# A graph network's edge sweep: another order of the pipeline's steps on TensorE and VectorE

**Profile.** How to read it: one execution, slowest core, us unless ns; L and a number is a source line. 1 busy time by engine, 2 the same in 40 slices (tenths; PEclk the granted TensorE clock), 3 DMA queues, 4 the chain that set the end, 5 groups by cost and what they waited for, 6 DMA issues and landing times. The chain is left out here.

```text
span 1127.2 us, 22676 instructions
## 1 busy us (share of the span) xinstructions
PE 939.6 (83%) x5515; PEld 606.2 (54%) x5516; DVE 864.7 (77%) x2260; ACT 473.3 (42%) x1431; POOL 739.9 (66%) x776
## 2 busy tenths in 40 slices
PE   4666779519999999687389999999999999999863
PEld 1133323205555554377367776677777767777543
DVE  7875554317787777686289998999999999999767
ACT  3344444203223333166245555555555555555420
POOL 5777777757777777000467877777877778787510
PEclk9676888759999999699689999999999999999996
DMA  9645566647777777112778888888888888888402
GB/s 340 253 190 201 227 234 237 237 142 213 215 211 213 213 213 204 24 49 82 238 228 259 260 260 247 253 257 258 253 256 257 248 251 260 256 262 258 140 1 94
DMA packets 130320, 239.33 MB, mean 212 GB/s; under 512 B 58068, under 2 KB 70906, under 8 KB 130140
## 3 DMA queue, kind: packets, MB, share of 16 engines
q0 software_dynamic: 39840, 164.07, 43.5%
q1 hardware_dynamic: 90044, 74.39, 23.4%
q10 hardware_dynamic: 384, 0.28, 0.1%
HBM read 184.55 MB, written 54.12 MB: 212 GB/s over the span
## 5 line engine op out<-in xcount | busy, mean ns | idle before, releaser
L888 PE MATMUL ps<-ring,aw 128*128 128x512 f32 x332 | 189.2, 658 | 19.4 <-DVE aw L836 12.8
L1250 POOL DMA_INDIRECT ring<-tab_d,ed x166 | 162.0, 976 | 64.6 <-issue 26.0
L805 POOL DMA_INDIRECT ring<-xt_d,ed x166 | 158.5, 955 | 59.7 <-issue 39.3
L1292 PE MATMUL ps<-oh,mm_sb 128*128 128x128 f32 x1328 | 186.1, 284 | 4.8 <-DVE acc L1420 4.8
L483 POOL DMA_INDIRECT slots_d<-stage,stage_pos x157 | 156.7, 998 | 47.9 <-issue 45.1
L1292 PEld LDWEIGHTS ps<-oh,mm_sb 128*128 128x128 f32 x1328 | 168.3, 193 | 21.1 <-issue 13.7
L1260 POOL TENSOR_TENSOR dot<-ring,ed 128x768 f32<-128x768 f32 x83 | 122.2, 1473 | 72.6 <-issue 51.1
L1346 ACT ACTIVATE ohs<-oh,ed 128x128 f32<-128x128 f32 x498 | 161.3, 388 | 2.1 <-DVE oh L1443 2.1
L1294 PE MATMUL ps<-ohs,mm_sb 128*128 128x384 f32 x332 | 135.5, 490 | 0.0
L596 PE MATMUL ps<-wf,x 32*128 32x512 f32 x320 | 71.9, 832 | 48.9 <-ACT stage L525 35.2
L889 PEld LDWEIGHTS ps<-ring,aw 128*128 128x128 f32 x332 | 65.0, 196 | 83.7 <-issue 83.7
(11 more groups left out here) (234 smaller groups left out, 1794.4 us busy)
## 6 DMA issues: line engine op xcount, KB each, us to landing
ef<-slots_d SPq DMA_DIRECT2D x83, 512.0 KB, 4.6
ilb<-f_d SPq DMA_DIRECT2D x83, 128.0 KB, 4.0
tab_d<-tabrow SPq DMA_DIRECT2D x5, 896.0 KB, 3.6
ed<-slots_d SPq DMA_DIRECT2D x166, 8.0 KB, 3.5
ring<-xt_d,ed POOLq DMA_INDIRECT x166, 3.8
ring<-tab_d,ed POOLq DMA_INDIRECT x166, 4.9
xt_d<-x SPq DMA_DIRECT2D x10, 257.0 KB, 3.3
out<-outrow SPq DMA_DIRECT2D x5, 512.0 KB, 2.8
```

Of the source, the lines that this page charges most:

```text
L805: gp.indirect_dma_start(xg[:, c, k, :], None, xt_d[:, :], bass.IndirectOffsetOnAxis(ap=ed[:, c, k, JD:JD + 1].bitcast(I32), axis=0))\
L888: pe.matmul(ps[:, 2 * u, :], aw[:, r, k, :], xg[:, c, k, 0:D], start=(alone or k == 0), stop=(alone or k == 1))
L1250: gp.indirect_dma_start(xj[:, r, k, :], None, tab_d[:, :], bass.IndirectOffsetOnAxis(ap=ed[:, c, k, JD:JD + 1].bitcast(I32), axis=0))\
L1292: pe.matmul(psA[:, P * m:P * m + P], mm_sb[:, u, k, P * m:P * m + P], oh[:, u, k, :], start=((alone or k == 0) and m == 0), stop=False)
```

**Old kernel.**

- median of 3 runs: 1128.93 us (1127.88 to 1133.19)
- the profiled execution's own time: 1128.93 us
- its span in the profile: 1127.2 us
- busy, whole span: PE, PEld, DVE: 939.6, 606.2, 864.7 us
- busy, whole span: ACT, POOL: 473.3, 739.9 us
- busy from 800 to 900 us: PE, PEld, DVE: 98.56, 71.83, 94.10 us
- busy from 800 to 900 us: ACT, POOL: 53.02, 77.88 us
- granted TensorE clock from 800 to 900 us: 1.00
- one hand-over: end of the softplus (L1388), start of the weight load of `factors` (L1333): 853.28 us, 853.52 us

**Task.**

```python
p0, p1 = split_irreps(irrep_linear(x, W_pre0, b_pre0, W_pre1))
ip1 = einsum('eum,eum->eu', p1[edge_dst], p1[edge_src]) / 3.0
s0 = concatenate([p0[edge_dst], p0[edge_dst], ip1], axis=-1)
...
w = ssp(edge_attr @ W_f1) @ W_f2 * (ssp(s0 @ W_s1) @ W_s2)      # ssp: softplus - log 2
w1, w2, w3, w4 = split(w, 4, axis=-1)
x0e, x1e = split_irreps(x[edge_src])
out0 = w1 * x0e * sh0[:, None] + w4 * (einsum('eum,em->eu', x1e, sh1) / sqrt(3.0))
out1 = w2[:, :, None] * x0e[:, :, None] * sh1[:, None, :] + w3[:, :, None] * x1e * sh0[:, None, None]
out = segment_sum(merge_irreps(out0, out1), edge_dst, num_segments=1250)
```

**Patch.** In the list of TensorE's steps, `sources` moves from behind `inner` to behind `sums(1)`, just ahead of `factors`. In VectorE's list, `products` moves from behind `messages` to the very end, behind `accumulate`. The lags of all steps, their instructions, their waits and the buffers stay as they are.

```diff
--- before.py
+++ after.py
@@ -1332,7 +1332,7 @@
                         rows = slice(HID * q, HID * q + HID)
                         mm = pe.matmul(psS[:, q, :], hs[rows, u, :], ws2[rows, :], start=True, stop=True)
                     mm.then_inc(f_ready, 1)
-                pipelined(pe, (2, inner), (1, sources), (4, sums(0)), (2, hidden), (4, sums(1)), (2, factors), ring=U)
+                pipelined(pe, (2, inner), (4, sums(0)), (2, hidden), (4, sums(1)), (1, sources), (2, factors), ring=U)
 
             @block.scalar
             def _(act):
@@ -1449,8 +1449,8 @@
                     v.wait_ge(ilb_in[c], n * 16)
                     after(v, hid_ready, g - 1)
                     v.tensor_scalar(ohT[:, u, :], ilb[:, c, :], pcol[:, 0:1], None, ALU.is_equal).then_inc(ohT_ready, 1)
-                pipelined(v, (3, one_hot), (3, weights), (4, accumulate_first), (4, target), (3, messages), (1, products), (2, softplus),
-                          (0, turned_one_hot), (4, accumulate), ring=U)
+                pipelined(v, (3, one_hot), (3, weights), (4, accumulate_first), (4, target), (3, messages), (2, softplus), (0, turned_one_hot), (4, accumulate),
+                          (1, products), ring=U)
```

**Estimate beforehand.** A closed chain through sources, products and the next inner was to bound the second sweep's turn at about 6.6 us against 6.19; 0.4 us times 83 turns, some 33 us, gave 1162 us, range 1142 to 1186 us.

**Outcome.** The edit cost 1.0% of the run time.

The kernel takes 1140.75 us after the change (median of 5 runs, 1139.82 to 1142.59), against 1128.93 us before (now 5 runs, 1127.13 to 1133.19). The ratio is 1.010, with a 95% interval of 1.0077 to 1.0125: slower by 1%, 11.8 us, about a third of what was forecast. The profiled execution took 1142.07 us, with a span of 1140.3 us; before, the span was 1127.2 us.

What follows compares the result with a forecast made beforehand.

Steps and rivals of the forecast that it cites:

- The chain's length: Second edge sweep: closed chain inner, both sums, hidden, sources, products, plus two hand-overs; 6.36 us and 0.1 to 0.4 more a turn.
- The upper bound of 0.24 us: Each of the chain's two hand-overs, into products and into the next inner, was estimated at 0.05 to 0.24 us.
- VectorE's other work fits under it: Second sweep: VectorE's steps other than products fit within the chain's turn of about 6.6 us.
- The extrapolation to 83 turns: Second sweep: 0.4 us more a turn, times 83 turns, gives some 33 us.
- The gather's wait: VectorE's wait for gathered rows at products, 26.4 us in all before, disappears, since it comes earlier than the new wait.
- The case against: Softplus and gather waits go, matmuls hand over faster; VectorE's roughly 5.95 us bounds a turn: 1109 us; chance of faster 0.08.
- The condition on TensorE's clock: Should TensorE's granted clock, 1.00 before, fall with the new gaps, the kernel takes more than 1162 us.

**Why the prediction was right in its direction and wrong in its size.**

**The main cause, and it was foreseen.** In the second sweep over the edges each turn takes every engine once through its list of steps. The change closes this turn into a chain that is longer than any engine's work. `products` (L1383), a multiplication, is VectorE's last step, and `inner` (L1277), TensorE's first, needs its result. `products` itself needs `sources` (L1321), which now comes behind nearly all that TensorE does in a turn, the two `sums` (L1292, L1294) and `hidden` (L1306). The turn went from 6.19 to 6.52 us in mid-sweep, TensorE's busy time fell from 294.33 to 279.81 us of 300, and it waited 43.8 us for `products` ahead of `inner`. The 77 turns in the middle of the sweep became 23.8 us longer. The forecast named this chain, this wait and its place. What failed is the size: 0.4 us a turn times 83 turns, 33 us, where the turn grew by 0.31 us in 77 turns and the other six did not grow, and the kernel by 11.8 us.

**The chain's length was set too high.** The forecast made it 6.36 us of work and 0.1 to 0.4 us for two hand-overs, about 6.6 us. The work came out at 6.39 us, though not term by term: `inner` took 0.71 us instead of 0.63, and sums(1) and `sources` 1.35 and 1.16 us instead of 1.63 and 0.93, which nearly cancel. The hand-overs measured 0.06 us (`sources` to `products`) and 0.05 us (`products` to `inner`), which gives the 6.50 us read. The upper bound of 0.24 us for one had come from a single gap between the end of the softplus and the weight load of `factors` in the kernel before. That gap was no hand-over: by the modelled ends TensorE was busy with sums(1) until 0.31 us behind the softplus. In 29 of the 48 turns between 700 and 1000 us of that same profile the gap was 0.05 or 0.06 us; it was 0.23 to 0.25 us in 12, and in all 12 sums(1) ended 0.30 to 0.32 us behind the softplus. With TensorE's new list alone, where TensorE stood idle at that point, it was 0.05 us. A gap between two engines is a hand-over only if the second one was idle in it, and one turn is not enough to read it from.

**"VectorE's other work fits under it" was wrong, though by chance it cost nothing.** A second chain, from sums(1) through `accumulate` (L1420), VectorE's step just ahead of `products`, ends at the same moment. With two of the four matmuls of `sources` left out of the changed kernel the turn stayed at 6.52 us; with `products` moved ahead of `accumulate` it was 6.55 us; with both it was 6.22 us (one run). So the loss has two causes of which each suffices. The trace had a sign of it: `products` starts exactly when VectorE is through with `accumulate`, 0.61 us behind its start, with no idle time. The Trainium skill (Perfetto Trace Analysis, Summary: the profiler window per engine type) says that the profiler only estimates the end of a matmul, and reports VectorE's at the write acknowledgement. A tie within 0.06 us between the two can't be judged by such ends, and here it took the runs.

**The extrapolation to 83 turns was wrong.** The forecast multiplied 0.4 us by all 83 turns, 33 us. In the profile the difference was 0.31 us over the 77 turns of the middle, 23.8 us, and the sweep's ends went the other way.

The last three turns, whose groups have two blocks, fell from 28.4 to 24.4 us. VectorE waits for sums(0) there, and `sources` no longer runs ahead of it: in turns at a granted clock of 1.00 that wait was 2.33 us before and 1.09 us after. The same order that lengthens the steady turn shortens these, but by less than 4.0 us. The first fell from 9.40 to 8.47 us, both at a clock of 1.00. The second took 10.36 us before at 0.84; with half of the gather left out, in the old order and at 1.00, it took 8.96 us, and after the change 8.10 us. Of the third only 8.67 us at 0.80 and 7.83 us at 1.00 are known. So about 1.8 us come from the order at the same clock, and 2.2 us stand where the clocks differ. Whether the old order itself brings the lower clock was not tested. The clock was 0.80 to 0.82 in the last of these turns in all three kernels with TensorE's old list, and 1.00 in four of the five with the new one. Ahead of `factors` TensorE stood idle for 2.13 us just before the clock fell, against 0.56 us after the change, but with half of the gather left out it stood idle there for 2.52 us and kept 1.00 through the next turn.

The first two turns fell by 3.4 us; the granted clock was 0.57 from 564 to 572 us in the profile before and 1.00 there after, so that this can't be booked to the change. The sweep's first step on VectorE, ahead of which all code is the same, came 4.4 us sooner, and the first softplus 3.3 us.

**The sum, from 33 us to 11.8 us.** The steady part was 9.4 us too high (0.09 us a turn over 77 turns, and 0.4 us for each of six turns that are not steady); 7.4 us came back at the sweep's ends, about 1.8 of them by the new order at the same clock; 3.3 us lay ahead of the first softplus; the profiles differ by 13.1 us where the medians differ by 11.8. The range, 1142 to 1186 us, began 1.25 us above the measured 1140.75 us.

**The gather's wait did disappear, and with it a part of what the turn had cost before.** Before, `products` waited 26.4 us for gathered rows, after 6.1 us, all in one wait. With half of the gather left out of the kernel before, the turn fell from 6.19 to 6.05 us and the kernel to 1111.76 us. Against that floor the new chain adds 0.47 us a turn. If all of that run's gain is the wait, and not in part that it moves less data, 0.14 us of this had been paid before as a wait for the gather, and what looks like a cost of 0.33 us is a larger one less a gain.

**The case against did not come, and its floor was not the right one.** It had the waits for the softplus and for the gather go and left a turn of 5.95 us by VectorE's work; 94.10 us busy of 100 at 6.19 us a turn make 5.82 us. The wait for the softplus' input grew instead, from 3.9 to 37.2 us. With half of the gather left out TensorE was busy 299.46 of 300 us and the turn 6.05 us: TensorE is the floor. No such floor could be reached while the chain was closed. The condition on TensorE's clock wasn't met either: the granted clock was 1.00 from 700 to 1000 us after the change too, with TensorE idle for 0.42 us in each turn.

**The two halves of the change can't be judged one by one.** TensorE's new list alone took 1209.12 us (a turn of 7.35 us), VectorE's alone 1245.87 us (7.68 us), one run each; both together took 1140.75 us. With `products` last, `sources` has to leave the way of sums(1) and `accumulate`; with `sources` late, `products` has to let `softplus` go first. Each move takes away most of what the other one costs.

The Trainium skill (Perfetto Trace Analysis, Optimization Strategy) reads a gap that repeats on the engine that should be full as a possible lack of buffers. TensorE's gap of 0.42 us ahead of `inner` in every turn is such a gap, but the buffers are single before and after, and the gap came with the order of steps alone. Whether a second buffer would close it was not tried.

**What to carry to other kernels.**

When steps move in a software pipeline, write down each closed way from a step round to its next instance, engine order included, and add the starts along it; the longest one is the turn, and a second one of nearly the same length means that mending the first brings nothing. Price a hand-over only where the receiving engine was idle, and from many turns. Multiply a difference per turn by the turns in which it holds, and look at the filling and the draining of the pipeline by themselves, with the granted clock of each stretch beside the time.

**What the runs showed of the hardware.**

- The turns before scatter with the gather. From the fifth turn on they take 5.80 to 7.00 us. With half of the gather left out most take 6.00 or 6.01 us, and after the change 6.49 to 6.56 us.
- One turn in eight is longer after the change, about 6.66 us. The kernel's loop runs over eight turns, and once in each pass `inner` starts 0.24 or 0.25 us behind the end of `products` instead of 0.05 or 0.06, with TensorE idle for 0.60 us ahead of it. Here the 0.24 us are no work of TensorE's own, as in the gap that the forecast had read; what takes them was not tried.
- A repeated gap of 0.42 us in 6.5 us left TensorE's granted clock at 1.00 from 700 to 1000 us.
- The code ahead of the sweep is the same in all these kernels, and yet the first turned one-hot of the sweep started at 540.4 us in one profile and at 547.2 us in another (546.8 us before the change, 542.4 us after). That is more than half of what the whole change cost, and the reason why the turns were compared rather than totals.
- With VectorE's list alone, `sources` started 1.06 us behind the start of `inner` on TensorE, with no other engine named as its releaser, and 0.63 us behind it in the kernel before. What takes the 0.43 us was not tried.
